# A recommendation tower on one core: ten lookup tables instead of seven, an unrolled program and a new order of the work

### What is the reference?

```python
e = jnp.stack([tbl_0[ids[:, 0]], ..., tbl_25[ids[:, 25]]], axis=1)      # 2048 x 26 x 128
sd = jnp.einsum('bfd,bd->bf', e, dense)
ss = jnp.einsum('bfd,bgd->bfg', e, e)
z = jnp.concatenate([dense, sd, ss[:, iu, ju]], axis=1)                 # iu, ju: pairs above the diagonal
h = jnp.concatenate([z, dense], axis=1)                                 # 2048 x 607
h = jnp.maximum(h @ W_top1 + b_top1, 0.0)                               # 512
h = jnp.maximum(h @ W_top2 + b_top2, 0.0)                               # 256
y = h @ W_top3                                                          # 1
```

### Which lines change?

- Tables 1, 10 and 12 join the looked-up ones: 10 are looked up, 16 gathered (256 gathers).
- The program is unrolled over all 8 steps.
- The ids of two looked-up tables are spread over the partitions by one product into PSUM (`spread_ids`); the one-hots are made by comparing that with the row number of each partition. The DMAs that spread ids are gone.
- `vec` has three slots of one tile with rows of 27 values, instead of two halves with rows of 32.
- Gram products fill a bank densely, 16 products of 26 columns in a row, a tile at a time; ACT copies two quarters of 32 samples out and DVE two.
- ACT makes all copies into `vec`. Lookups go table by table between transposes, Gram products and layers; half of the next step's lookups are done in the step before.
- GpSimd reads the ids where they lie (`ids_all`). Dense rows are loaded and transposed step by step, W_top1 and W_top2 in pieces of 512 columns.

```diff
-LOOKED = (20, 21, 22, 23, 24, 25, 2)
+LOOKED = (20, 21, 22, 23, 24, 25, 1, 2, 10, 12)
-        vec_t = sb("vec_t", [P, TS, JJ, Q, 32])
-        gram = sb("gram", [P, GC, Q, SJ])
+        vec = sb("vec", [P, NSLOT, P, V])
+        gram = sb("gram", [P, F, P])
...
-            with pool.Fori(0, NS) as i:
-                for t in range(TS):
-                    pool.wait_ge(s_staged, i * TS + t + 1)
...
+            for n in range(NT):
+                for k in range(NB):
+                    if n >= TS:
+                        pool.wait_ge(s_rows, (n - TS) * NB + k + 1)
+                    for slot, f in enumerate(BATCH[k]):
+                        pool.indirect_dma_start(
+                            out=rows[:, n % TS, k, slot, :], out_offset=None, in_=tables[f],
+                            in_offset=bass.IndirectOffsetOnAxis(ap=ids_all[:, n, f:f + 1], axis=0),
+                        ).then_inc(s_gath[n % TS][k], 16)
...
+            def spread_ids(i, pair):
+                r = i * NPX + pair
+                nc.tensor.matmul(ps_id[:].rearrange("p x s -> p (x s)"), pick[:, r:r + 1].broadcast_to((P, P)), ids_f[:],
+                                 start=True, stop=True).then_inc(s_id, 1)
...
+            def gram_products(n):
+                pe.wait_ge(s_copied, COPIED_BEFORE[n])
...
+                for g in range(JJ):
+                    for q in range(Q):
+                        s = q * JJ + g
+                        last = nc.tensor.matmul(
+                            ps_g[n % TS][32 * q:32 * q + F, g // GROUPS, (g % GROUPS) * F:(g % GROUPS + 1) * F],
+                            at[:, s, 1:V], at[:, s, 0:F], start=True, stop=True)
...
+            def first_half(i):
+                lookup(i, 5)
+                transposes(TS * i, 0)
+                if i >= 2:
+                    layer_three(i - 2)
+                lookup(i, 6)
+                transposes(TS * i, 1)
+                lookup(i, 7)
+                transposes(TS * i, 2)
+                transpose_dense(i)
+                lookup(i, 8)
+                transposes(TS * i, 3)
+                lookup(i, 9)
+                lookup(i + 1, 0)
+                gram_products(TS * i)
+
+            def second_half(i):
+                lookup(i + 1, 1)
+                transposes(TS * i + 1, 0)
+                if i >= 1:
+                    layer_one(i - 1, (0, 1))
+                lookup(i + 1, 2)
+                transposes(TS * i + 1, 1)
+                if i >= 1:
+                    layer_one(i - 1, (2, 3))
+                lookup(i + 1, 3)
+                transposes(TS * i + 1, 2)
+                if i >= 1:
+                    layer_two(i - 1, 0)
+                transposes(TS * i + 1, 3)
+                if i >= 1:
+                    layer_two(i - 1, 1)
+                lookup(i + 1, 4)
+                gram_products(TS * i + 1)
...
+            def make_onehot(i, x):
+                if x % 2 == 0:
+                    dve.wait_ge(s_id, i * NPX + x // 2 + 1)
+                for part in range(NO):
+                    h = part_no(i, x, part)
+                    if h >= NO:
+                        dve.wait_ge(s_ohused, h - NO + 1)
                     for k in range(HK):
-                        last = nc.vector.tensor_scalar(onehot[0:PK, h % NO, k, :], block_no[0:PK, h // NO, :],
-                                                       float((h % NO) * HK + k), None, ALU.is_equal)
+                        e = part * HK + k
+                        last = nc.vector.tensor_scalar(onehot[0:PK, part, k, :], ps_id[0:PK, x % 2, :],
+                                                       entry_f[0:PK, e:e + 1], None, ALU.is_equal)
                     last.then_inc(s_oh, 1)
```

More of the change, by code:

```diff
@@ L53 @@
 HK = NK // NO
[L54 to L71, removed]
+GATHERED = [[(3, 1, 4)], [(7, 2, 4)], [(0, 8, 2), (18, 1, 2)], [(14, 1, 4)]]
+BATCH = [[f + n * step for f, step, count in runs for n in range(count)] for runs in GATHERED]
+NB = len(BATCH)
+assert sorted([f for b in BATCH for f in b] + list(LOOKED)) == list(range(F))
 fp32 = mybir.dt.float32
@@ L77, with copy_order, place_items @@
 ACT = mybir.ActivationFunctionType
-def copied_by(engine, m):
-    return COPIER[:m].count(engine)
+def copy_order():
+    begun = [("pair", 0, 0), ("pair", 0, 1), ("pair", 0, 2)]
+    done = [("pair", 0, 0), ("pair", 0, 1)]
+    for i in range(NS):
+        a, b = TS * i, TS * i + 1
+        more = i + 1 < NS
+        begun += [("rows", a, 0), ("pair", i, 3), ("rows", a, 1), ("rows", a, 2), ("dense", i, 0), ("pair", i, 4),
+                  ("rows", a, 3)] + [("pair", i + 1, 0)] * more
+        done += [("pair", i, 2), ("rows", a, 0), ("rows", a, 1), ("pair", i, 3), ("rows", a, 2), ("dense", i, 0),
+                 ("rows", a, 3), ("pair", i, 4)]
+        begun += [("rows", b, 0)] + [("pair", i + 1, 1)] * more + [("rows", b, 1), ("rows", b, 2), ("rows", b, 3)]
+        begun += [("pair", i + 1, 2)] * more
+        done += [("pair", i + 1, 0)] * more + [("rows", b, 0), ("rows", b, 1)] + [("pair", i + 1, 1)] * more
+        done += [("rows", b, 2), ("rows", b, 3)]
+    assert sorted(begun) == sorted(done)
+    return begun, done
+BEGUN, DONE = copy_order()
+NTB = 3
+def place_items():
+    bank, need, left = {}, {}, [0] * NTB
+    for item in BEGUN:
+        n = left.index(min(left))
+        bank[item], need[item] = n, left[n]
+        left[n] = DONE.index(item) + 1
+    return bank, need
+BANK, FREE_AFTER = place_items()
 NZ = 3
@@ L98 @@
 assert max(ZR) <= P and ZR[-1] < P
+ZC = 1 + NZ
+H1C = N1 // P
+H1AT = [ZC, ZC + 1, 0, 1]
 def pair_rows():
     start = [D]
-    for c in range(GC):
+    for c in range(F):
         start.append(start[-1] + F - c)
@@ L148, in build @@
[L148 to L153, removed]
+        rows = sb("rows", [P, TS, NB, 4, D])
+        rows_d = sb("rows_d", [P, TS, D])
+        dense_t = sb("dense_t", [P, 2, SB])
+        vec = sb("vec", [P, NSLOT, P, V])
+        gram = sb("gram", [P, F, P])
@@ L184, in build @@
         s_lo = sem("s_lo")
[L185 to L195, removed]
+        s_wraw = [sem(f"s_wraw{m}") for m in range(2)]
+        s_wsum = sem("s_wsum")
+        s_whi = sem("s_whi")
+        s_wlo = sem("s_wlo")
+        s_id = sem("s_id")
         s_oh = sem("s_oh")
@@ L220, in build, with h1_out, h2_out, part_no @@
         s_out = sem("s_out")
[L222 to L243, removed]
+        ZMOVED = [TS * 16 * sum(b[2] == c for b in BLOCKS) for c in range(NZ)]
+        def h1_out(i, n):
+            if i == NS - 1:
+                return ps_g[n // 2][:, n % 2, 0:SB]
+            return ps_g[0][:, n % 2, n // 2 * SB:(n // 2 + 1) * SB]
+        def h2_out(n):
+            return ps_g[0][:, 0, n * SB:(n + 1) * SB]
+        y_out = ps_g[0][:, 1, 0:2]
+        def part_no(i, x, part):
+            return (i * NX + x) * NO + part
+        COPIED_BEFORE = [DONE.index(("pair", n // 2, NPX - 1) if n % 2 == 0 else ("rows", n, NB - 1)) + 1
+                         for n in range(NT)]
+        ZORDER = (0, 2, 3, 1)
+        def copy_gram(copy, n, quarters, done):
+            t = n % TS
+            for q in quarters:
+                last = copy(gram[64 * t:64 * t + F, :, q * JJ:(q + 1) * JJ].rearrange("v c (b g) -> v c b g", b=2),
+                            ps_g[t][32 * q:32 * q + F, :, 0:GROUPS * F].rearrange("v b (g c) -> v c b g", c=F))
+            last.then_inc(done, 1)
+        MOVED = [[16 * (n // TS * TS + n % TS + 1) * sum(b[2] == c for b in BLOCKS) for c in range(NZ)] for n in range(NT)]
         block = ctx.enter_context(nc.Block())
@@ L266, in _ @@
[L266 to L269, removed]
+                    sp.dma_start(staged[x % NSTAGE][lo:hi], table[lo:hi]).then_inc(s_tab[x], 16)
+                if x == 4:
+                    load_dense(0)
             sp.dma_start(b2s[:], b2).then_inc(s_w, 16)
             sp.dma_start(w3s[:], w3).then_inc(s_w, 16)
-            sp.wait_ge(s_lo, NX - NSTAGE + 1)
@@ L289, in step @@
[L289 to L299, removed]
-            sp.wait_ge(s_yready, 1)
-            for half in range(2):
-                sp.dma_start(out.rearrange("(h q i s) o -> h i q (s o)", h=2, q=Q // 2, i=NS)[half],
-                             y_t[half * NS:(half + 1) * NS].rearrange("i (q s) -> i q s", q=Q // 2)
-                             ).then_inc(s_out, 16)
@@ new lines, in begin_item, with lookup @@
+            def begin_item(item):
+                if FREE_AFTER[item]:
+                    pe.wait_ge(s_copied, FREE_AFTER[item])
+            def lookup(i, x):
+                if i >= NS:
+                    return
+                item = ("pair", i, x // 2)
+                if x % 2 == 0:
+                    begin_item(item)
+                if i == 0:
+                    pe.wait_ge(s_lo, x + 1)
+                o = ps_t[BANK[item]][:, 2 * (x % 2):2 * (x % 2) + 2, :]
+                for part in range(NO):
+                    if x % 2 == 1 and part == 2 and (i, x) != (NS - 1, NX - 1):
```

(264 more changed lines are left out.)

532 lines of the change are left out of this document (172 added, 360 removed).

### Where does the old version spend its time?

The page is one execution under the profiler, slowest core; times in us unless marked ns, Lnnn a source line. Parts: engine busy times, 40 slices in busy tenths (PEclk is TensorE's granted clock), DMA queues, the critical chain, the costliest instruction groups (busy, mean ns, idle before and its releaser), DMA issues.

```text
span 431.3 us, 14322 instructions
## 1 busy us (share of the span) xinstructions
PE 319.9 (74%) x5953; PEld 299.3 (69%) x5953; DVE 224.2 (52%) x717; ACT 172.0 (40%) x337; POOL 308.9 (72%) x314
## 2 busy tenths in 40 slices
PE   2586749495795968787696958978598939868566
PEld 2486639394794957786595948878498838868566
DVE  4577668324692157733495147823478146912331
ACT  2357343316341353427333263426325443414422
POOL 5787787777787777777777777777777778777310
PEclk9989977689895988989698897989679986969769
DMA  8997213242232322242232422332232421321110
GB/s 242 206 258 251 49 49 85 57 135 58 53 74 55 135 58 70 68 134 55 54 80 54 135 55 53 80 134 55 51 86 51 140 54 50 78 55 49 30 36 2
DMA packets 19171, 37.45 MB, mean 87 GB/s; under 512 B 6311, under 2 KB 12107, under 8 KB 19020
## 3 DMA queue, kind: packets, MB, share of 16 engines
q0 software_dynamic: 9824, 20.03, 18.7%
q1 hardware_dynamic: 9324, 17.09, 13.7%
HBM read 33.95 MB, written 0.01 MB: 79 GB/s over the span
## 4 chain that ended last, share of the span: by engine, by line
POOL 69%; issue 23%; PE 4%; DMA 2%; ACT 1%; DVE 1%; POOLq 0%; ACTq 0%
POOL rows L323 69%; PE ps_g L428 1%; DMA z_lo<-gram 1%; PE ps_h L443 1%; DMA ids_all<-in_ids 1%; PE ps_g L409 1%; PE ps_h L453 1%; DMA rows<-in_tbl,ids_cur 1%; DVE gram L503 0%; ACT gram L503 0%; POOLq L315 0%; PE ps_t L364 0%; ACT early L590 0%; DVE z_lo L714 0%; ACT z_hi L609 0%
## 5 line engine op out<-in xcount | busy, mean ns | idle before, releaser
L323 POOL DMA_INDIRECT rows<-in_tbl,ids_cur x304 | 306.3, 1008 | 95.4 <-issue 92.3
L531 ACT COPY vec_t<-ps_t 128x512 f32<-128x512 f32 (+2 forms) x94 | 72.8, 846 | 140.2 <-PE ps_t L364 73.4
L384 PE MATMUL ps_t<-onehot,tab_hi 125*128 125x256 f32 x424 | 109.7, 297 | 13.5 <-DVE onehot L675 11.9
L384 PE MATMUL ps_t<-onehot,tab_lo 125*128 125x256 f32 x424 | 108.0, 293 | 0.0
L675 DVE TENSOR_SCALAR onehot<-ids_row 125x256 fp32r<-125x256 f32 x448 | 104.0, 300 | 4.8 <-ACT ids_row L570 3.0
L384 PEld LDWEIGHTS ps_t<-onehot,tab_hi 125*128 125x128 f32 x424 | 85.9, 203 | 15.0 <-issue 14.8
L364 PE MATMUL ps_t<-ident,rows 128*128 128x128 f32 x304 | 49.6, 304 | 62.4 <-DMA rows<-in_tbl,ids_cur 56.7
L503 DVE COPY gram<-ps_g 26x208 f32<-26x208 f32 x128 | 47.1, 368 | 78.8 <-PE ps_g L409 77.5
L364 PEld LDWEIGHTS ps_t<-ident,rows 128*128 128x128 f32 x304 | 36.3, 152 | 71.7 <-issue 46.2
L384 PEld LDWEIGHTS ps_t<-onehot,tab_lo 125*128 125x128 f32 x424 | 85.9, 203 | 0.0
L409 PE MATMUL ps_g<-vec_t 128*26 128x26 f32 x4096 | 59.7, 206 | 24.4 <-ACT gram L503 9.8
(11 more groups left out here) (50 smaller groups left out, 227.8 us busy)
## 6 DMA issues: line engine op xcount, KB each, us to landing
ids_row<-in_ids_steps SPq DMA_DIRECT2D x7, 896.0 KB
rows<-in_tbl,ids_cur POOLq DMA_INDIRECT x304, 2.6
gram<-in_tbl SPq DMA_DIRECT2D x7, 448.0 KB
z_lo<-gram SPq DMA_DIRECT2D x16, 72.0 KB
early<-in_r_dense_features SPq DMA_DIRECT2D x4, 256.0 KB, 11.6
early<-in_W_top SPq DMA_DIRECT2D x1, 1024.0 KB
ids_row<-in_ids_steps SPq DMA_DIRECT2D x1, 768.0 KB
gram<-in_W_top SPq DMA_DIRECT2D x1, 512.0 KB, 15.8
```

The lines of the kernel that those rows point to most:

```text
L323: pool.indirect_dma_start(out=rows[:, t, SLOT[f], :], out_offset=None, in_=tables[f], in_offset=bass.IndirectOffsetOnAxis(ap=ids_cur[:, t, ...
L384: last = nc.tensor.matmul(o, tab[0:PK, x + n, b, :], onehot[0:PK, part, k, :], start=(b == 0 and tab is tab_hi), stop=(b == NK - 1 and tab ...
L531: last = copy(*views)
```

### What were the times without the change?

| | |
|---|---|
| median of 3 runs (lowest to highest) | 434.3 us (431.13 to 434.37) |
| the profiled execution: time, span | 433.63 us, 431.3 us |
| busy: PE, DVE, ACT, POOL | 319.9, 224.2, 172.0, 308.9 us |
| granted TensorE clock, mean | 0.861 of full |
| chain that ended last, by engine | POOL 69%, issue 23%, PE 4%, DMA 2% |
| gathers | 304, first start 4.6 us, last 402.3 us |

### What was expected?

The prediction took TensorE to become the bound: eight steps of 44.2 us (354 us), about 12 us of start and about 26 us of end, summing to 392 us, with 373 to 416 us 8 times in 10.

### Faster or slower?

The edit cost 7.2% of the run time.

The changed kernel takes 465.1 us (median of 4 runs, 462.0 to 466.7) against 434.3 us (median of 4, 431.1 to 435.0): a ratio of 1.072 with a 95% interval of 1.065 to 1.078. It is slower.

What follows compares the result with a forecast made beforehand.

Steps and rivals of the forecast that it cites:

- the step time: Each of eight steps: 44.2 us of TensorE work against 42.2 us of gathers, so eight steps take 354 us.
- Gathers: GpSimd's indirect gathers: 256 instead of 304 at 1.32 us, about 338 us; GpSimd alone would allow some 370 us.
- TensorE becomes the bound: In each step, added lookups (5.9 us) and id spreading (1.2 us), less transposes (1.0 us), give TensorE 44.2 us.
- A start of 12 us: At the start, DVE splits ten tables and makes their one-hots ahead of TensorE; about 12 us.
- The way to the other side: One-hots from PSUM at 0.425 us: 8.4 us more per step, about 457 us; slower by over 1% given 0.05.
- the central case: Whole kernel: TensorE-bound steps plus start and end, 392 us; faster by over 1% given 0.92.
- The Gram at its old busy time: Within TensorE's step: the old 38.12 us busy was the base, with no term for a changed Gram.

### Why was the prediction wrong?

The main cause of the slowdown is the price of a one-hot. The change compares ids in PSUM with a row number read from a tile, and that takes 0.40 us where the kernel before, with ids in SBUF and a constant, took 0.23 us. With both operands put back alone (which leaves out the right ids), the changed kernel took 421.3 us, 1.9% less than the kernel before, instead of 465.1 us. Each operand has its share: with only the source in SBUF it took 432.6 us and 0.30 us per one-hot, with only the constant 444.1 us and 0.34 us.

The Trainium skill, page "VectorE: DVE Perf Modes", section "Why PSUM operands drop a tier", says that an operand in PSUM holds a 32-bit operation at the plain rate, while its section "The perf-mode tier table" gives an operation with a scalar twice that rate from SBUF. With that rule the trace agrees in direction: 0.34 us from PSUM against 0.22 us from SBUF, both with a constant. What the scalar read from a tile adds, another 0.06 us in PSUM and 0.08 us in SBUF, is known from these runs alone.

The step of the prediction that failed is the step time: it set a step equal to the sum of TensorE's busy time, 44.2 us, and put two waits at nothing, TensorE's for one-hots and its idle time among the Gram products. The steps took 49.6 us. With the one-hots put back they took 46.3 us; with half as many Gram products of twice the columns (which leaves out the products of every second sample) and the slow one-hots, 44.1 us; with both, 39.8 us. Of the 73 us between the forecast of 392 us and 465 us, 44 went with the one-hots. The other 29 are about as large as the 28.4 us of idle time before Gram products in that kernel, which the sum did not hold; but the start was late there too, so this is a fit of sizes and not a proof.

Point by point:

- **Gathers: right.** The prediction took 48 of 304 gathers away, 338 us for the rest, and said that GpSimd alone would allow some 370 us. In the changed kernel GpSimd left the chain; with the one-hots as before and half the Gram products the last gather started at 336.5 us and the kernel took 372.8 us, with GpSimd back in 24% of the chain.
- **TensorE becomes the bound: half right.** TensorE and DVE took the chain over from GpSimd. The sum of 44.2 us per step agrees with 43.8 us busy in a 50 us window, but that is luck in part: busy time holds short waits, and in the same six steps with the one-hots put back TensorE was busy 41.6 us each instead of 43.4. The granted clock also rose, from 0.89 in the window that the sum was taken from to 0.97. The steps took 49.6 us on average (layer one of the first step began at 116.1 us and of the seventh at 413.5), because TensorE waited: before the first tile's Gram products of a step six tables stand one behind the other on DVE, 20.3 us of one-hots, and that stretch took 20.0 us, 16.0 with the one-hots put back; and in the Gram products TensorE paused. At 5.4 us a step it is some 38 us over seven steps.
- **A start of 12 us: wrong.** With 12 us of start and half a step of 44.2 us the first Gram products would have begun at about 34 us; they began at 55.4. The ten tables are split and compared on DVE one after the other, 4.27 us each, while TensorE's lookup of one takes about 2 us. With both operands put back the first Gram products began at 41.1 us. The start and the steps are together about 59 of the 73 us between 392 and 465; the rest was not taken apart.
- **The way to the other side: named, and given too small a chance.** The prediction gave 457 us if a one-hot took 0.425 us, from the row of another DVE operation that reads PSUM, and a chance of 0.05 for slower. (Its 8.4 us in each of eight steps would make 459.) The one-hots took 0.40 us and the kernel 465 us. That the two times lie so close is luck: the prediction charged the one-hots some 65 us, and they cost 44; the rest came from elsewhere, by the sizes above mostly from the idle time in the Gram, which it did not have. Of the rows it showed, the only one of a DVE operation reading PSUM stood at 0.425 us against 0.23 us for the one-hots; the central case had no row for its belief that they would stay hidden. Two causes made up the 0.40, and only one of them had been thought of.
- **The Gram at its old busy time: a term too small.** The sum took the Gram's busy time and left out the idle time between its products. In the kernel before the Gram takes 59.7 us of products and 24.4 us of idle time before them, mostly for copies out of the banks. The change's dense outputs do away with those waits, but the run of a whole tile brings pauses: 56.6 us and 29.7 us. The sum is nearly the same, 84.1 and 86.3 us. So the Gram did not make the change slower, but a gain that the new layout seemed to promise turned into another wait, and it now lies on the chain, where gathers used to cover it. With half as many products of twice the columns alone, the changed kernel took 416.2 us.

Two other explanations fell. Unrolling alone made the kernel before 1.1% slower (437.8 us, interval 0.6 to 1.6%), so it may be a part of the loss, but not its main cause. Whether the long runs of Gram products would also pause inside a loop, no run shows. TensorE's clock is no cause of the loss as a whole: the granted clock rose from 0.861 to 0.944 on average.

### What carries over to other kernels?

Taking work from the engine that holds the chain hands the chain to others; add the new step up as a sequence, with the waits between engines in program order, and not as one engine's busy time. When a small operation runs hundreds of times, look up a row with the same operands, memory of the source and kind of scalar included: here 0.17 us on 640 one-hots decided whether the change won or lost. Copy what is compared many times to SBUF first, if the copy is cheaper than the difference times the count (that copy was not tried here). For products of a few columns count instructions, not columns.

### What did the runs show of the hardware that was not expected?

- A comparison of 125x256 elements on DVE, in a row of sixteen: 0.22 us from SBUF with a constant, 0.30 us from SBUF with a scalar from a tile, 0.34 us from PSUM with a constant, 0.40 us from PSUM with a scalar from a tile. The two parts nearly add.
- Gram products of 26 columns in runs of 256 records: in 15 of the changed kernel's 16 tiles TensorE pauses with nothing shown that it waits for, most often once, after 126 to 254 records and for 0.4 to 2.4 us. Before the pause records go by at 9 to 19 ns each (192 in 1.80 us, 191 in 3.63 us). The one tile without a pause takes 4.76 us, as long as others with one. With 128 records of 52 columns 15 of 16 tiles ran without such a pause, and a tile takes 1.7 to 3.4 us. The Trainium skill, page "Runtime: NRT & Kernel Launch", section "Instruction fetch mechanics", says that instructions arrive in blocks of 256 and that this is mostly hidden. If these pauses are such an arrival, it isn't hidden here; no run shows what they wait for.
- Straight code with shorter runs pauses less: the unrolled kernel before, whose Gram runs of 128 and 64 records are broken by waits for copies, had 18.2 us of issue before its Gram's loads and products against 55.4 us.
- After the pause of 2.00 us the granted clock was 0.50 (1.2 GHz) from 265.4 to 268.0 us, and the lookups' products followed at 0.21 us instead of 0.12. The clock also fell behind the tile without a pause (0.50 at 187 to 189 us), so the pause is not shown to be the cause. With half as many Gram products and the slow one-hots the granted clock was 1.00 over six whole steps, 109 to 374 us.
